# Reloads of the deferred gate/up tiles three slots later in an attention and FFN layer

## The diff under test

Two delays, counted in slots, between the end of a tile and the load of the next tile into the same buffers: 31 becomes 34 in pass A, and 29 becomes 32 in pass B. With the delays inside a tile (11 slots in A, 9 in B), a set of buffers comes round every 45 slots instead of 42 in A, and every 41 instead of 38 in B, where no other piece is due at the same slot. Each set of buffers is reloaded 11 times in each pass. Everything else is the same.

```diff
@@ pa_fin
         if t + 4 < PWN:
-            schedule(31, lambda: pa_load(t + 4))
+            schedule(34, lambda: pa_load(t + 4))
         if pa2_done[0] == PWN:
             schedule(2, m4_resolve)
@@ pb_quant
         if t + 4 < PWN:
-            schedule(29, lambda: pb_load(t + 4))
+            schedule(32, lambda: pb_load(t + 4))
         if pb2_done[0] == PWN:
             schedule(2, m5_resolve)
```

## The program it belongs to

```
xn = layernorm(x)
s  = softmax(rope(xn Wq') rope(xn Wk')' / 8) (xn Wv') Wo'          # attention
xq = act_qdq(xn)                                  # 16 bits, one scale per tensor
up   = act_qdq(xq @ dequant4(w_up).T)
gate = act_qdq(xq @ dequant4(w_gate).T)
gate = act_qdq(gate * fixed_qdq_u16(sigmoid(gate)))
o    = act_qdq(gate * up)
y  = x + s * silu(o @ dequant4(w_down).T)
```

## Where the time went without the edit

| what | value |
| --- | --- |
| time, median of 2 runs | 3342.33 us (3328.63 to 3356.02) |
| profiled execution, its own time | 3327.04 us |
| its span, slowest core (core 7) | 3326.0 us |
| spans of the 8 cores | 3302.3 to 3326.0 us |
| TensorE matmul busy | 2123.7 us (64%) |
| VectorE busy | 1897.3 us (57%) |
| ScalarE busy | 1422.7 us (43%) |
| GpSimd busy | 491.9 us (15%) |
| exps of attention | 1024, 1143.0 us, 1116 ns each |
| mean granted TensorE clock, core 7 | 0.825 of full |

### Profiler output for the unedited kernel

One profiled execution on the slowest core, in us unless ns is written; L12 is line 12 of the kernel. 1 busy time (PEld: TensorE's weight loads), 2 busy tenths in 40 slices (PEclk: granted clock), 3 DMA queues, 4 the chain that ended last, 5 costly groups with the idle time before them and its releaser, 6 DMA issues.

```text
span 3326.0 us, 27751 instructions; the slowest of 8 cores (3302.3 to 3326.0 us)
## 1 busy us (share of the span) xinstructions
PE 2123.7 (64%) x8288; PEld 660.5 (20%) x8288; DVE 1897.3 (57%) x2387; ACT 1422.7 (43%) x1395; POOL 491.9 (15%) x420
## 2 busy tenths in 40 slices
PE   1223324667409889557777776775777778672899
PEld 0101101222104333211111111111111111110343
DVE  4656662879648678534655365546557646610454
ACT  3222120111100000068888887885778877780000
POOL 3656652320000000000000000000000000001220
PEclk9666767778859999778988888987888888886898
DMA  5556554221443553451312314234354533305663
GB/s 162 161 152 174 155 158 142 79 79 46 34 76 143 155 158 143 125 125 51 92 61 81 84 53 94 89 57 147 106 136 149 122 107 114 94 1 123 192 197 120
DMA packets 405986, 377.38 MB, mean 113 GB/s; under 512 B 252742, under 2 KB 303946, under 8 KB 405840
## 3 DMA queue, kind: packets, MB, share of 16 engines
q1 hardware_dynamic: 382544, 293.80, 32.7%
q0 software_dynamic: 23296, 81.80, 8.5%
HBM read 174.16 MB, written 161.50 MB: 101 GB/s over the span
## 4 chain that ended last, share of the span: by engine, by line
PE 29%; DVE 24%; ACT 23%; POOL 7%; SPq 7%; DMA 5%; issue 4%; DVEq 0%; POOLq 0%; ACTq 0%
PE P L69 29%; ACT arena L75 22%; DVE arena L72 6%; SPq L88 4%; POOL rr L78 4%; DVE rr L72 3%; DVE stat L72 3%; SPq L82 2%; DVE sB L72 2%; DVE sA L72 2%; DVE sD L72 2%; POOL dqstage L78 2%; DVE sE L72 2%; DVE sF L72 2%; DMA red_scr<-nrm 2%
## 5 line engine op out<-in xcount | busy, mean ns | idle before, releaser
L69 PE MATMUL P<-arena 128*128 128x512 bf16 (+2 forms) x7936 | 1995.5, 416 | 1149.2 <-DMA arena<-xn_scr 299.1
L75 ACT ACTIVATE arena<-P,scbc 128x1024 bf16<-128x1024 f32 x1024 | 1143.0, 1116 | 285.2 <-PE P L69 254.3
L69 PEld LDWEIGHTS P<-arena 128*128 128x128 bf16 (+2 forms) x7936 | 629.6, 103 | 2517.9 <-issue 2173.9
L78 POOL TENSOR_TENSOR arena<-arena 64x512 bf16<-64x512 bf16 x32 | 40.1, 1254 | 2177.8 <-DVE arena L72 1088.5
L72 DVE COPY arena<-P 1x512 f32<-1x512 f32 (+1 forms) x96 | 83.0, 865 | 447.1 <-PE P L69 445.3
L75 ACT ACT_TABLE_LOAD x3 | 3.8, 1283 | 675.0 <-PE P L69 658.1
L72 DVE CAST arena<-P 128x1024 bf16<-128x1024 f32 (+1 forms) x80 | 81.0, 1013 | 256.6 <-PE P L69 187.5
L72 DVE RECIPROCAL rr<-arena 1x1024 f32<-1x1024 f32 x32 | 209.4, 6543 | 1.1
L78 POOL TENSOR_TENSOR rr<-wnat,sF 128x1024 f32<-128x1024 f32 x72 | 137.6, 1912 | 267.9 <-DVE sF L72 267.4
L72 DVE TENSOR_SCALAR arena<-arena,scbc 128x1024 f32<-128x1024 f32 x192 | 149.3, 777 | 31.1 <-DMA arena<-up_scr 24.3
L75 ACT ACTIVATE stat<-stat 128x1 f32<-128x1 f32 x32 | 6.5, 204 | 343.0 <-DVE stat L72 343.0
(11 more groups left out here) (88 smaller groups left out, 1476.4 us busy)
## 6 DMA issues: line engine op xcount, KB each, us to landing
arena<-gate_scr SPq DMA_DIRECT2D x48, 512.0 KB, 7.5
t_scr<-arena SPq DMA_DIRECT2D x48, 512.0 KB, 2.6
arena<-t_scr SPq DMA_DIRECT2D x48, 512.0 KB, 8.4
arena<-up_scr SPq DMA_DIRECT2D x48, 512.0 KB, 9.1
t_scr<-arena SPq DMA_DIRECT2D x384, 64.0 KB, 1.7
arena<-t_scr POOLq DMA_DIRECT2D x64, 384.0 KB, 5.8
wnat<-wu POOLq DMA_DIRECT2D x24, 512.0 KB, 4.5
wnat<-wg POOLq DMA_DIRECT2D x24, 512.0 KB, 4.8
```

The source lines that it names most:

```text
L69: return self.op("PE", getattr(self.nc.tensor, m)(*a, **k))
L75: return self.op("AC", getattr(self.nc.scalar, m)(*a, **k))
L78: return self.op("PL", getattr(self.nc.gpsimd, m)(*a, **k))
```

## Measured

The edit cost 0.66% of the run time.

The changed kernel takes 3359.51 us (median of 43 runs), the kernel before 3335.59 us in the same comparison (median of 42). The ratio is 1.0066, 95% interval 1.0047 to 1.0085: it is slower, by some 22 us. (Both medians include executions in which one die ran at a lower granted clock; the ratio leaves those out.) The profiled execution took 3352.37 us; the spans of its cores run from 3331.2 to 3351.3 us, before from 3302.3 to 3326.0.

What follows compares the result with a forecast made beforehand. The prediction took the exps and matmuls of attention's 1024 slots to set the pace, disturbed by deferred pieces. Its terms, -13 + 13 + 5 - 5 = 0 us, gave 3336 us, range 3308 to 3366 us.

Steps and rivals of the forecast that it cites:

- its zero: Whole kernel: the predicted net change, -13 + 13 + 5 - 5 = 0 us, giving 3336 us.
- the last tile and m5 (the last reduction) come 66 slots later: Attention loop: 2 x 11 x 3 = 66 slots later, so m5 falls on the last slots or just behind them.
- m5's wait inside the loop (-13 us): Attention loop: m5 had held VectorE 13.56 us and TensorE 12.69 us; that wait goes away there, -13 us.
- comes back at the end (+13): End of the loop: m5's wait returns ahead of the last normalization, +13 us.
- part of a last tile (+5): End of the loop: perhaps part of a last tile adds to m5's returning wait, +5 us.
- the number of collisions with the loop stays the same: Attention loop: the deferred pieces collide as often as before, though the work per slot falls by 7%.
- -5 us for the thinner spread: Attention loop: 96 tiles spread over 66 more slots, work per slot down 7%, given -5 us.
- the way the bunches fall against the evictions: Attention loop: bunches of tiles against the evictions every 32 slots shift at random, some 15 us either way.
- several last tiles run bare behind the loop: Past slot 1024: two tiles, their loads and stores, and m5 make some 40 us, so 3376 us; no separate chance given.

## Review

### Why the prediction was wrong: its zero left out where in a block a piece falls

**The main cause.** The changed kernel is 22 us slower (ratio 1.0066, 1.0047 to 1.0085) because its spacing puts more of the deferred VectorE work where it stands in the way: at the head of a block, among the steps of the softmax normalization. (A block is the 32 slots of 512 queries; its head is the last slot before it and its first nine.) There VectorE takes its instructions in order, and TensorE, also in order, waits for the normalization before it can go on with scores. In pass A 35 pieces with VectorE work fall on heads, 25 before. In pass B they are no more (12, before 14), but they come in pairs ahead of the matmuls that spread the reciprocal: in three of the blocks 18 to 28, before in one. Over seven traces a block of pass B took 45.2 us with no quantize piece ahead of those matmuls, 49.6 with one and 54.2 with two, and ten blocks with pieces elsewhere at the head took 43.9 to 45.8.

The test: a kernel with delays of 30 and 29 slots, which ends its passes about as late in the loop as the changed one does, and with a rule that keeps the deferred VectorE work off the heads. Its time from first to last exp was 1514.7 us instead of 1571.2, and the whole kernel became 1% faster than before (0.9902, 0.9853 to 0.9952).

This is how it looks in the timeline of core 7, at the head of block 8, before the change (VectorE, then TensorE):

```profile
1816.75 6.54 DVE L72 RECIPROCAL rr<-arena 1x1024 f32<-1x1024 f32 x1
1827.38 1.22 DVE L72 COPY arena<-P 64x1024 f32<-64x1024 f32 x1 [4.08 <-PE P L69]
...
1825.28 1.93 PE L69 MATMUL P<-rr,onesP 1*64 1x512 f32 x4
...
1831.39 0.37 PE L69 MATMUL P<-bfB,id_sb 64*64 64x512 bf16 x1 [0.73 <-POOL bfB L78]
```

And the same block of the same core in the changed kernel (VectorE, TensorE, ScalarE):

```profile
1824.43 1.42 DVE L72 TENSOR_SCALAR sB<-sB 128x1024 f32<-128x1024 f32 x2
1825.89 1.23 DVE L72 SCALAR_TENSOR_TENSOR arena<-sB,arena 128x1024 f32<-128x1024 f32 x1
1827.15 1.22 DVE L72 TENSOR_REDUCE sF<-arena 128x1 f32<-128x1024 f32 x1
...
1828.60 0.75 DVE L72 TENSOR_SCALAR sB<-arena,scbc 128x1024 f32<-128x1024 f32 x1
1829.39 0.75 DVE L72 TENSOR_SCALAR arena<-sB,scbc 128x1024 f32<-128x1024 f32 x1
1830.18 6.54 DVE L72 RECIPROCAL rr<-arena 1x1024 f32<-1x1024 f32 x1
...
1845.08 1.22 DVE L72 COPY arena<-P 64x1024 f32<-64x1024 f32 x1
...
1836.86 3.64 PE L69 MATMUL P<-rr,onesP 1*64 1x512 f32 x4 [0.23 <-DVE rr L72]
...
1841.17 1.11 ACT L75 ACTIVATE arena<-P,scbc 128x1024 bf16<-128x1024 f32 x1 [4.57 <-PE P L69]
1842.71 1.12 ACT L75 ACTIVATE arena<-P,scbc 128x1024 bf16<-128x1024 f32 x1 [0.43 <-PE P L69]
1844.24 1.12 ACT L75 ACTIVATE arena<-P,scbc 128x1024 bf16<-128x1024 f32 x1 [0.42 <-PE P L69]
```

Before, the reciprocal of the softmax sums starts right behind the eviction and is done at 1823.29 us, two microseconds ahead of the matmuls that spread it. In the changed kernel the finish of one tile and the quantize of another stand in front of it. It starts 5.8 us later within VectorE's queue (1824.43 to 1830.18), the matmuls wait until 1836.86, and ScalarE has no scores for 4.57 us. Two more finish pieces (1836.75 to 1845.05) then hold up the copy that the next step needs. In blocks 5, 8, 11 and 14 of pass A, which all have this order in the changed kernel, the slot with these matmuls takes 5.4 to 5.8 us on this core, where before it took 3.0 in blocks without a piece ahead of them. These four blocks take 51.6 us each in the mean over cores, against 48.4 for blocks 1 to 15 before, which makes some 13 us.

In pass B it is larger, since a quantize piece holds VectorE for 5.9 us. Block 28 of core 7 in the changed kernel, with three of them at its head:

```profile
2820.96 3.12 DVE L72 TENSOR_SCALAR arena<-arena,scbc 128x1024 f32<-128x1024 f32 x4
...
2826.82 6.54 DVE L72 RECIPROCAL rr<-arena 1x1024 f32<-1x1024 f32 x1
2833.40 3.12 DVE L72 TENSOR_SCALAR arena<-arena,scbc 128x1024 f32<-128x1024 f32 x4
...
2839.27 3.12 DVE L72 TENSOR_SCALAR arena<-arena,scbc 128x1024 f32<-128x1024 f32 x4
...
2845.13 1.22 DVE L72 COPY arena<-P 64x1024 f32<-64x1024 f32 x1
...
2833.51 3.64 PE L69 MATMUL P<-rr,onesP 1*64 1x512 f32 x4 [3.95 <-DVE rr L72]
...
2849.13 0.60 PE L69 MATMUL P<-bfB,id_sb 64*64 64x512 bf16 x1 [6.29 <-POOL bfB L78]
```

and with the pieces kept out of the head of the block:

```profile
2762.48 6.54 DVE L72 RECIPROCAL rr<-arena 1x1024 f32<-1x1024 f32 x1
2774.91 1.22 DVE L72 COPY arena<-P 64x1024 f32<-64x1024 f32 x1 [5.89 <-PE P L69]
...
2772.55 2.19 PE L69 MATMUL P<-rr,onesP 1*64 1x512 f32 x4
...
2779.64 0.60 PE L69 MATMUL P<-bfB,id_sb 64*64 64x512 bf16 x1 [0.30 <-POOL bfB L78]
```

TensorE's two waits, 3.95 and 6.29 us, are gone or 0.30 us, and the block takes 46.3 us instead of 57.6 (means of eight cores). (It has two tiles in this block where the changed one has three; but blocks with four tiles and none at the head took 44 to 46 us.) That TensorE doesn't take the score matmuls that stand behind a waiting one is what the Trainium skill says too, in TensorE: Matmul & The Clock Gate, section "Step-by-step: what each phase is for": only weight loads are pulled ahead, matmuls stay in program order. The trace agrees as far as it goes: TensorE ran no matmul in the 3.95 and the 6.29 us.

**A second cause in pass A.** Block 12 takes 54.1 us, though its order of pieces is that of blocks 6, 9 and 15, which take 49.1 to 49.4. One slot makes the difference, 6.0 us in the mean over cores against 2.2 in block 9. On core 4:

```profile
2050.81 0.75 DVE L72 TENSOR_SCALAR sC<-arena,scbc 128x1024 f32<-128x1024 f32 x1 [11.87 <-DMA arena<-gate_scr]
...
2052.45 1.06 ACT L75 ACTIVATE sC<-arena 128x1024 f32<-128x1024 f32 x1 [5.20 <-DVE arena L72]
```

Block 12 begins a pair of heads, and the tile's load was issued at 2039.62 us, behind the transfers for the next pair (2025.11 to 2039.57). VectorE waited for it, ScalarE for VectorE, and the next exp stands behind the tanh on ScalarE. This is some 5 us, and it repeats in the two other kernels with the 34-slot delay (53.1 and 54.1 us); with the pieces kept off the heads the block takes 49.0. With the 13 us above that is 18; the other blocks of pass A gave some 3 us back, and +15 is left. No run tested this wait by itself.

**Point by point.**

- That the last tile and m5 (the last reduction) come 66 slots later, at the end of the loop or behind it: right. Followed through the heap, m5 moves from slot 960 to 1027, and the stretch that had moved 1 GB/s now moves 134.
- That m5's wait inside the loop (-13 us) comes back at the end (+13), with part of a last tile (+5): right in kind, too large. The block that had m5 became 10.8 us shorter, the tail (last exp to output projection) 10.4 us longer, with the tile in it. The tile seems to add nothing of its own: with all tiles brought inside the loop the tail was still 28.8 us, against 29.3. With only pass A's delay changed, m5 stayed in the loop and cost its block 52.1 instead of 41.2 us, about the same again. The end of the loop is a wash; it is not where the 22 us are.
- That the number of collisions with the loop stays the same, with -5 us for the thinner spread: this is the step that failed. It priced the pieces by their number and not by their slot. The number of pieces is the same, but not their place in the block, as told above. Measured, pass A cost +15.0 us, the blocks with its end and m4 +1.8, and pass B up to block 28 +7.2: +24 where the prediction had -5. With +24 in its place, the sum -11 + 10 + 24 gives the 23 us that the trace shows. How far the place accounts for it: in pass A four blocks make some 13 us, with 5 more from a late load and 3 given back, and in pass B the means above (45.2, 49.6, 54.2) make 5 of the 7.
- That the way the bunches fall against the evictions shifts at random, by 15 us either way: the mechanism was named here, but left out of the sum, and it is not random. The heap hands out one piece per slot, so pieces that come due together slip. In the changed kernel the round of pass A, 45 slots by its delays, slips to 48, one and a half blocks: after the first rounds it starts at slots 1 and 17 to 19 of a block in turn, and every third block gets the same bad order. Before, the starts wandered (1, 14, 27, 8, 21, 1, 15, ...). Blocks 0 to 15 repeated within 1.3 us in three kernels with the 34-slot delay (793.3, 792.0, 793.0 us), and within 0.8 us in two with 31 (778.3, 779.1). The order could have been counted from the code ahead of the run.
- That several last tiles run bare behind the loop, 3376 us, the way named to the slow side: it didn't come. One tile slipped past the end. The kernel came out slower by another way.

**How much of it is the clock.** TensorE's granted clock has two levels here, 1.2 and 2.4 GHz. Where TensorE waits at a block's head, more time is granted at the lower one: over block 8 of core 7 the mean was 0.88 of full before and 0.76 in the changed kernel. After the waits above, at the lower level, exps start 1.53 us apart (1841.17, 1842.71, 1844.24), and ScalarE waits 0.42 us for the matmuls each time; at the upper level they start 1.15 us apart (23 in 26.41 us at the end of the loop). Inside the loop the lower level was granted for 435 us before, 473 us in the changed kernel and 387 us with the pieces kept off the heads (means of eight cores). As an estimate from these rows, a microsecond at the lower level loses 1 - 1.15/1.53 = 0.25 us: 38 us more of it make 9 of the 13 us between the two loops, and the 86 us between the changed kernel and the one with the pieces kept off the heads make 21 of the 56. This is the most that it can be by these rows, since some of the low time is itself spent waiting. So the lower clock comes with the waits and likely adds to them; no run held the clock fixed, and the split is not shown. The Trainium skill says, in TensorE: Matmul & The Clock Gate, section "What's actually happening", that the clock falls back to 1.2 GHz when the engine has been idle; the 0.88 and 0.76 fit that.

What stays open: how the changed kernel's own delays would do with the heads kept free; why blocks of pass A with four tanh pieces still take 49 to 50 us with nothing at their heads; and how m5's 10 us could be hidden at all, since it cost about that much in every schedule tried.

### What to carry to other kernels

Work that fills gaps in a loop isn't priced by its amount but by what stands behind it in the same in-order queue. Pieces of 5.9 us of VectorE work in mid-block were free here, up to four in a block, and two of them at a block's head, ahead of matmuls that wait for a reciprocal, cost 9 us. So before changing a delay in a schedule with a period, count through the code at which phase of the period each piece lands, also whether the two periods lock, and keep filler out of the phases where a dependent chain runs through the same engine. Here that rule gained 1%, where three slots of delay lost 0.7%.

### What the runs showed of the hardware that was not expected

- A reciprocal over one partition of 1024 elements holds VectorE for 6.54 us, where a copy of 64 x 1024 takes 1.22 us. The Trainium skill, in VectorE: DVE Perf Modes, section "First, the fixed hardware budget", calls it an iterative divide with a repeat count of 8; it gives no duration, and no run here shows that this is what makes it 5.4 times the copy. It is the longest instruction of the chain at the head of every block.
- A maximum of one number per partition, sent through DRAM to be reduced over the partitions, is slow: from the issue of the 512-byte store to the reduction of what was loaded back it took 11.2 us before (2884.68 to 2895.90) and 14.8 us in the changed kernel (3020.88 to 3035.70). Before, with this wait in the loop, VectorE stood still for 13.56 us and TensorE, behind VectorE, for 12.69.
- The cores agree closely on the cost of a block: the standard deviation over eight cores was mostly 0.3 to 1.0 us of 48 (up to 3.8 us in blocks with m4), so that the mean of one profiled execution resolves differences of about 1 us in most blocks, while the 10 timed runs of the kernel with free heads left an interval of half a per cent, or 16 us, on either side.
